# A new front with a PSUM bank for each of batches 0 to 2, and thirteen zero products on TensorE

## The chip, the cores and the metric

The kernel runs on one core of one Trainium2 chip. The metric is the device time in microseconds (us) of one execution. Lower is better.

## What is computed

One transformer block on x of shape (8, 256, 128), that is 8 batches of 256 tokens with 128 channels, all in fp32, with a condition vector of 64 values per batch:

```python
styles = cond @ (affine_w / 8).T + affine_b                # one scale per batch and channel
dcoefs = rsqrt(sum((weight * styles)**2, axis=in) + 1e-8)
y = clip(((x * styles) @ weight.T) * dcoefs + bias, -256, 256)
q, k, v = y @ Wq.T + bq, y @ Wk.T + bk, y @ Wv.T + bv      # 16 heads of 8 channels
q, k = rope(q), rope(k)
att = softmax(causal(q @ k.T / sqrt(8)))                   # 256 x 256 per head and batch
x = x + (att @ v) @ Wo.T + bo
U = cond @ W_dec + b_dec                                   # (129, 30) per batch
param = U @ V                                              # a 128x128 weight and a bias per batch
h = gelu((x @ param[:-1] + param[-1]) @ bin(w1).T + b1)    # bin(w) = mean|w| of a row * sign(w)
out = x + h @ bin(w2).T + b2
```

## The kernel before, in words

Channels lie on the 128 partitions, tokens along the free dimension. Each engine has its own program, written out by hand as a list of calls; the lists are the order of the work, and semaphores join them.

**Front of a batch b.** `modulate(b)` (ScalarE) scales X into XM; `y_product(b)` (TensorE) multiplies with the weight into the PSUM bank PIN; `demodulate(b)` (ScalarE) evicts it to Y1, `clip(b)` (VectorE) to Y. `qk_product(b)` writes q and k into PIN, `take_qk(b)` (ScalarE) evicts them. `v_product(b)` writes v into PIN, `take_v(b)` evicts it to VA. The rope is two sine products, a cosine product and a sum: for batch 0 on VectorE, for batch 1 on both (`cosine(1)` on POOL), for the rest on POOL. The fp32 result is split into three bf16 parts: `part1(b)` on ScalarE, the other two by `split` on POOL (`split_first` on VectorE for batch 0). As all of it passes through the one bank PIN, `y_product(b + 1)` waits for `v_ready`, that is for `take_v(b)`.

**Stack.** `store_parts(b)` (SP queue) writes the parts to DRAM with four DMAs, `stack_rows(b)` reads them back with eight, four for each half of the heads, so that q and k stand six deep on 48 partitions of QS and KS, of which there are three sets (`SLOTS`). The remaining partitions carry the rows of the causal mask, filled once: `set_rows(0)` and `set_rows(1)` on VectorE, `copy_rows` for the third set by two SBUF-to-SBUF DMAs from the first set (78 and 80 partitions of 8 KB), issued on the ACT queue. It waits for `rows_set` 2.

**Maxima and scores.** `scores_for_max(b, n)`, n from 0 to 11, writes score units into one of three banks PSM; `reduce_max` (VectorE) reads each. Per half of the heads `split_max` (VectorE), `turn_max` (TensorE) and `take_max` (ScalarE) bring the negated maxima into NM, and `place_max` (SP) puts them by two small DMAs as two more rows into QS. `scores(b, u)` then writes score units with the maximum already subtracted into one of three banks PST, and `exponent(b, u)` (ScalarE) takes the exponential of each. `pv` multiplies with v into POUT; `take_out`, `turn_out`, `normalise`, `turn_heads`, `take_heads`, `out_product` and `residual` finish the attention, all through POUT.

**Loop.** A turn s of 0 to 6 has twelve units ("tick" in the code). In each, TensorE does `scores_for_max(s + 1, tick)` and `scores(s, tick)`; the front of batch s + 3 and the finish of batch s − 1 are spread over the units. The SP queue has, per turn, `place_max(s, 1)`, `stack_rows(s + 2)`, `place_max(s + 1, 0)`, `store_parts(s + 3)`, and in turn 4 behind these `turn_decoded`, two transfers with a wait between them.

**Decoder and tail.** `decode(0..3)` on TensorE and `take_decoded(0..3)` on ScalarE make U. `mean_magnitudes` (five activations with a sum) and `signs` (two) on ScalarE prepare the binarized weights. Behind the loop a written-out list interleaves batch 7's scores, the decoder's weights and the feed-forward products (`o2_product`, `h_product`, `f_product`).

**Loads.** SP issues CONDAFF, WVEC, X of batch 0, WQKV, ROWSB, ROPE, X of batch 1 (L242 to L248). At the same time the ACT queue issues WDEC (968 KB), the rest of X (768 KB), MATS (128 KB), VDEC (136 KB), W12 and W12N (512 KB each) in `load_bulk`.

Of the kernel before, what the change touches and what calls it, by code (L numbers as in the profile page):

```python
# [31 lines left out]
P = 128  # L32
B = 8
# [23 lines left out]
def build(nc, xT, condaff, wvecs, wqkvT, rope, rowsb, wdec, mats, vdec, w12, w12n, zeros2, outT):  # L57
    with ExitStack() as ctx:
# [22 lines left out]
        W12 = sb("W12", [P, 2, F])  # L81

# [5 lines left out]
        ROOT = sb("ROOT", [P, 2])  # L88
        UDEC = sb("UDEC", [2 * B, UC])
# [26 lines left out]
        W12N = PX[:, 10, :].rearrange("p (s f) -> p s f", s=2)  # L116
        ABS = PX[:, 11, 0:F]
# [9 lines left out]
        FT = sb("FT", [P, 2, 2 * L])  # L127

# [13 lines left out]
        PWB = [PSM[0], PSM[1], PSM[2]]  # L142
        PDEC = [PST[0], PST[1], PST[2], POUT]
# [16 lines left out]
        root_set = sem("root_set")  # L160
        third_set = sem("third_set")
# [79 lines left out]
        def _(sp):  # L241
# [6 lines left out]
            sp.dma_start(X[:, L:2 * L], xT[:, L:2 * L]).then_inc(in_x1, 16)  # L248

# [53 lines left out]
            for s in range(-3, B + 1):  # L303
# [4 lines left out]
                if 0 <= s + 1 < B:  # L308
                    place_max(s + 1, 0)
# [17 lines left out]
        def _(pe):  # L327
            mm = pe.matmul


            pe.wait_ge(in_first, 32)
            mm(PIN[:, 0:B], AFF[:, :], COND[:, :], start=True, stop=True).then_inc(prep_psum, 1)
            pe.wait_ge(prep, 3)
            mm(PSM[0][:, 0:B], WM2[:, :], STY2[:, :], start=True, stop=True).then_inc(prep_psum, 1)

            def y_product(b):
                pe.wait_ge(xm_ready, b + 1)
                if b == 0:
                    pe.wait_ge(prep, 1)
                else:  # L340
                    pe.wait_ge(v_ready, b)
                if b >= SLOTS:
                    pe.wait_ge(m_sb, 2 * (b - SLOTS) + 2)
                mm(PIN[:, 0:L], WM[:, :], XM[:, b % 2, :], start=True, stop=True).then_inc(y_psum, 1)

            def qk_product(b):
# [5 lines left out]
                mm(PIN[:, 0:L], WQKV[:, 0:C], Y[:, b % 2, :], start=True, stop=True)  # L352
                mm(PIN[:, L:2 * L], WQKV[:, C:2 * C], Y[:, b % 2, :], start=True, stop=True) \  # L353
                    .then_inc(qk_psum, 1)

            def v_product(b):
                pe.wait_ge(qk_sb, 2 * (b + 1))
                for t in range(T):
                    m = mm(PIN[:, t * P:(t + 1) * P], Y[:, b % 2, t * P:(t + 1) * P], WQKV[:, 2 * C:],
# [3 lines left out]
            def scores_for_max(b, n):  # L363
# [18 lines left out]
            def turn_max(b, half):  # L382
# [3 lines left out]
                if b == 0 and half == 0:  # L386
                    pe.wait_ge(in_rows, 16)
                    pe.wait_ge(v_ready, SLOTS)
# [808 lines left out]
```

## Time and profile before

| what | value |
|---|---|
| time, median of 3 runs | 188.08 us (186.8 to 188.41) |
| the profiled execution's own time | 186.44 us |
| its span | 184.6 us |
| PE busy, share of the span | 147.9 us, 80% |
| DVE, ACT busy | 102.5 us each, 56% |
| POOL busy | 59.1 us, 32% |
| mean granted TensorE clock | 0.952 |

PE is TensorE, DVE VectorE, ACT ScalarE, POOL GpSimd, SP the queue that issues most DMAs. The span runs from the first to the last event of the core; the time is the span and what the device needs around it. A busy share is a mean over stages with different limits. By fortieths of the span, in tenths busy, and with the granted clock of TensorE:

```profile
PE   0224890099578999999999999579999999999992
DVE  0105794086869488587685985764982502050253
ACT  3103354005799599596895976552875767444230
POOL 7000043206849638568388296050000000000000
PEclk9999998557999999999999999978999999999999
DMA  5980078557127354446382283452000000001013
```

### The profile page before, as it was taken

Reading aid. Unit: us, or ns where it says so; the run is one execution under the profiler, and the core shown is the slowest. Engines: PE = TensorE matmul, PEld = TensorE weight load, DVE = VectorE, ACT = ScalarE, POOL = GpSimd, SP = SyncE. Lnnn points to the kernel's source line nnn. Section 1 sums busy time; section 2 is a strip of 40 time slices with the busy share of each in tenths; the row PEclk is TensorE's granted clock in tenths of the full one; section 3 lists DMA queues with packets and bytes.
Section 4 is the critical chain, followed back from the end, with each engine's and each line's share of the span. In section 5 each row is a group of like instructions: output and inputs, shape, how many; then the busy total and the mean of one; then the engine's idle time right before and its main releaser. Section 6 shows DMA issues by size and latency. Waiting matters only on the chain.

```text
span 184.6 us, 4123 instructions
## 1 busy us (share of the span) xinstructions
PE 147.9 (80%) x1574; PEld 105.6 (57%) x1574; DVE 102.5 (56%) x200; ACT 102.5 (56%) x213; POOL 59.1 (32%) x60
## 2 busy tenths in 40 slices
PE   0224890099578999999999999579999999999992
PEld 0202340076466686886886987476889765454461
DVE  0105794086869488587685985764982502050253
ACT  3103354005799599596895976552875767444230
POOL 7000043206849638568388296050000000000000
PEclk9999998557999999999999999978999999999999
DMA  5980078557127354446382283452000000001013
GB/s 190 384 320 0 0 206 212 164 154 113 51 75 174 90 133 75 118 104 108 91 166 68 80 157 90 83 135 47 5 2 5 2 4 0 0 0 57 0 57 114
DMA packets 14801, 17.69 MB, mean 96 GB/s; under 512 B 2166, under 2 KB 12006, under 8 KB 14612
## 3 DMA queue, kind: packets, MB, share of 16 engines
q1 hardware_dynamic: 13830, 13.05, 28.8%
q10 hardware_dynamic: 952, 4.39, 7.4%
q8 instruction: 12, 0.20, 0.5%
q14 instruction: 7, 0.06, 0.1%
HBM read 10.64 MB, written 5.37 MB: 87 GB/s over the span
## 4 chain that ended last, share of the span: by engine, by line
PE 34%; POOL 28%; issue 18%; DMA 8%; ACT 4%; DVE 4%; SPq 3%; POOLq 0%; ACTq 0%
POOL RS L870 8%; PE PST L555 6%; PE PSM L573 6%; DMA X<-xT 5%; POOL REST L884 4%; POOL PARTS L890 4%; POOL RP L878 4%; POOL RC L863 4%; PE POUT L432 3%; ACT PARTS L689 3%; POOL PARTS L887 2%; PE PIN L543 2%; PE PSM L565 2%; PE PSM L555 2%; PE PST L409 2%
## 5 line engine op out<-in xcount | busy, mean ns | idle before, releaser
L972 DVE TENSOR_REDUCE MX<-PSM 128x2 f32<-128x512 f32 (+1 forms) x96 | 61.5, 683 | 30.0 <-PE PSM L379 29.4
L704 ACT ACTIVATE PX<-PST 128x512 f32<-128x512 f32 x96 | 52.2, 591 | 11.5 <-PE PST L410 8.8
L379 PE MATMUL PSM<-KS,QS 128*128 128x128 bf16 x256 | 35.4, 230 | 9.3 <-DMA KS<-parts 9.1
L379 PEld LDWEIGHTS PSM<-KS,QS 128*128 128x128 bf16 x256 | 22.2, 103 | 12.4 <-DMA KS<-parts 9.5
L863 POOL TENSOR_TENSOR RC<-QK,ROPE 128x512 f32<-128x512 f32 x7 | 9.9, 1417 | 47.6 <-ACT QK L682 47.6
L409 PE MATMUL PST<-QS,KS 128*128 128x128 bf16 x128 | 21.3, 221 | 3.7 <-DMA QS<-NM 2.9
L377 PE MATMUL PSM<-KS,QS 65*128 65x128 bf16 x128 | 22.6, 230 | 0.2 <-DVE MX L972 0.2
L432 PE MATMUL POUT<-PX,VA 128*32 128x256 f32 x256 | 20.4, 391 | 1.9 <-ACT PX L704 1.9
L410 PE MATMUL PST<-QS,KS 65*128 65x128 bf16 x128 | 21.3, 221 | 0.0
L682 ACT ACTIVATE QK<-PIN,WVEC 128x256 f32<-128x256 f32 x16 | 6.7, 470 | 16.6 <-PE PIN L353 16.3
L409 PEld LDWEIGHTS PST<-QS,KS 128*128 128x128 bf16 x128 | 12.3, 99 | 5.8 <-DMA QS<-NM 3.7
L870 POOL TENSOR_TENSOR RS<-QK,ROPE 64x512 f32<-64x512 f32 x12 | 15.3, 1279 | 0.9
L377 PEld LDWEIGHTS PSM<-KS,QS 65*128 65x128 bf16 x128 | 12.9, 103 | 2.5 <-DVE MX L972 1.6
L410 PEld LDWEIGHTS PST<-QS,KS 65*128 65x128 bf16 x128 | 12.6, 98 | 1.2
L415 PE MATMUL PST<-QS,KS 128*128 128x128 bf16 x128 | 12.7, 224 | 0.5 <-ACT PX L704 0.5
L435 PE MATMUL POUT<-PX,VA 128*32 128x128 f32 x256 | 12.8, 273 | 0.0
L730 ACT ACTIVATE NM<-PIN 16x256 bf16<-16x256 bf16 x16 | 5.8, 363 | 12.1 <-PE PIN L392 12.1
L435 PEld LDWEIGHTS POUT<-PX,VA 128*32 128x32 f32 x256 | 8.4, 111 | 5.8 <-issue 0.4
L555 PE MATMUL PST<-PX,SG1F 128*128 128x512 f32 x24 | 11.6, 597 | 0.0
L352 PE MATMUL PIN<-Y,WQKV 128*128 128x256 f32 x16 | 6.8, 512 | 5.8 <-DVE Y L941 5.8
L813 ACT ACTIVATE PX<-PST,WVEC,ALPHA 128x512 f32<-128x512 f32 x12 | 9.0, 777 | 4.0 <-PE PST L555 3.8
L573 PE MATMUL PSM<-PX,SG2F 128*128 128x512 f32 x24 | 11.1, 592 | 0.0
(95 smaller groups left out, 233.3 us busy)
## 6 DMA issues: line engine op xcount, KB each, us to landing
parts<-PARTS SPq DMA_DIRECT2D x32, 128.0 KB, 1.9
KS<-parts SPq DMA_DIRECT2D x16, 128.0 KB, 3.9
QS<-parts SPq DMA_DIRECT2D x16, 128.0 KB, 3.9
QS<-parts SPq DMA_DIRECT2D x16, 64.0 KB, 3.6
KS<-parts SPq DMA_DIRECT2D x16, 64.0 KB, 4.1
PX<-wdec ACTq DMA_DIRECT2D x1, 967.5 KB, 4.9
X<-xT ACTq DMA_DIRECT2D x1, 768.0 KB, 7.0
outT<-PX SPq DMA_DIRECT2D x3, 256.0 KB, 2.5
```

The costliest lines, as they stand in the source:

```text
L377: mm(out[:, at:at + P], QS[s][0:KST, h, q], KS[s][0:KST, h, 0:P], start=True, stop=True)
L379: m = mm(out[:, at:at + P], QS[s][:, h, q], KS[s][:, h, q], start=True, stop=True)
L409: mm(out[:, i * L:i * L + P], KS[s][:, h, 0:P], QS[s][:, h, 0:P], start=True, stop=True)
L410: m = mm(out[:, i * L + P:(i + 1) * L], KS[s][0:KST, h, 0:P], QS[s][0:KST, h, P:L], start=True, stop=True)
L432: mm(POUT[32 * j:32 * j + 32, cols:cols + L], values(b, 0, half, g, j), PX[:, px + g, j * L:(j + 1) * L], start=(g == 0), stop=False, skip ...
L435: m = mm(POUT[32 * j:32 * j + 32, cols + P:cols + L], values(b, 1, half, g, j), PX[:, px + 2, (4 * g + j) * P:(4 * g + j + 1) * P], start= ...
L555: mm(PH[n][:, :], SG1F[:, n * P:(n + 1) * P], O2[:, p % 2, :], start=True, stop=True) \
L573: m = mm(PF[p % 2][:, :], SG2F[:, n * P:(n + 1) * P], HS[p % 2][:, n, :], start=(n == 0), stop=(n == NF - 1))
L704: nc.scalar.activation(PX[:, 6 * (b % 2) + u // 2, 512 * (u % 2):512 * (u % 2) + 512], PST[(12 * b + u) % 3][:, :], ACT.Exp, scale=float(D ...
L863: pool.tensor_tensor(RC[:, :, :], QK[:, :, :], ROPE[:, 0, :].unsqueeze(1).to_broadcast([P, 2, L]), ALU.mult).then_inc(rope_cos, 1)
L870: pool.tensor_tensor(RS[o:o + 64, :, :], QK[a:a + 64, :, :], ROPE[a:a + 64, 1, :].unsqueeze(1).to_broadcast([64, 2, L]), ALU.mult) \
L972: v.tensor_reduce(MX[:, b % 2, t, h0:h0 + nh], PSM[(12 * b + n) % 3][:, :].rearrange("p (h k) -> p h k", h=nh), AX.X, ALU.max) \
```

## The change

**Banks.** `PFRONT = [PIN, PSM[1], PSM[2]] + [PIN] * 5`: the y, q, k and v products of batch 1 go to PSM[1], those of batch 2 to PSM[2]. `y_product(b)` no longer waits for `v_ready` for b of 1 and 2; instead the score units 1 and 2 of batch 0, which use these banks, wait for `take_v(1)` and `take_v(2)`.

**Zero products.** VectorE first sets the bf16 tile WARM (128 x 512) to zero. TensorE multiplies it with its own first 128 columns into POUT, thirteen times: 5 ahead of the first product, 1 behind it, 2 ahead of `y_product(0)`, 2 behind it, 3 ahead of the first score unit. Nothing reads the results.

**Loads.** `load_bulk` is gone. SP issues WDEC and the rest of X behind its own loads. MATS, VDEC, W12, W12N are issued by the ACT queue at the head of turn 1. The first of them is awaited by `turn_out(0)` in unit 3 of that turn. W12N has a tile of its own, ABS lies in FT.

**Front's order.** ScalarE: `demodulate(0)` ahead of `modulate(1)`; `copy_rows` directly behind `take_qk(0)`; the v evictions behind `take_qk(1)` and `part1(1)`. VectorE: `clip(1)` ahead of `rope_sum(0)`, `set_rows(1)` behind `rope_sum(1)`, `clip(2)` ahead of `rope_sum(1)`. The first maxima are placed by the ACT queue (`place_first_max`).

**Later work of ScalarE.** `mean_magnitudes` moves from the front to the head of turn 6, `signs` from unit 7 of turn 0 to unit 5 of turn 5, `modulate(s + 4)` from unit 8 to 11.

**Order in loop and tail.** `turn_out` moves behind `scores_for_max` of its unit, `turn_max(s + 1, 0)` too, `pv(s − 1, 0, 1)` behind the first score unit, `out_product` from unit 6 to 9, `normalise` from unit 3 to 4. In the tail the same calls stand in another order (cut here).

```diff
+        PFRONT = [PIN, PSM[1], PSM[2]] + [PIN] * (B - SLOTS)
...
             sp.dma_start(X[:, L:2 * L], xT[:, L:2 * L]).then_inc(in_x1, 16)
+            sp.dma_start(WDEC[:, :], wdec).then_inc(in_dec, 16)
+            sp.dma_start(X[:, 2 * L:], xT[:, 2 * L:]).then_inc(in_x, 16)
...
-                if 0 <= s + 1 < B:
+                if 0 < s + 1 < B:
                     place_max(s + 1, 0)
...
+            def warm(n):
+                for _ in range(n):
+                    mm(POUT[:, :], WARM[:, 0:P], WARM[:, :], start=True, stop=True)
+
+            pe.wait_ge(warm_set, 1)
+            warm(5)
             pe.wait_ge(in_first, 32)
             mm(PIN[:, 0:B], AFF[:, :], COND[:, :], start=True, stop=True).then_inc(prep_psum, 1)
+            warm(1)
...
-                else:
-                    pe.wait_ge(v_ready, b)
                 if b >= SLOTS:
+                    pe.wait_ge(v_ready, b if b > SLOTS else 1)
                     pe.wait_ge(m_sb, 2 * (b - SLOTS) + 2)
-                mm(PIN[:, 0:L], WM[:, :], XM[:, b % 2, :], start=True, stop=True).then_inc(y_psum, 1)
+                mm(PFRONT[b][:, 0:L], WM[:, :], XM[:, b % 2, :], start=True, stop=True).then_inc(y_psum, 1)
...
+                if b == 0 and n in (1, 2):
+                    pe.wait_ge(v_ready, n + 1)
...
+            warm(2)
             y_product(0)
+            warm(2)
             qk_product(0)
-            v_product(0)
             y_product(1)
             decode(0)
             qk_product(1)
+            y_product(2)
             decode(1)
+            v_product(0)
+            decode(2)
+            qk_product(2)
             v_product(1)
-            decode(2)
-            y_product(2)
+            v_product(2)
+            warm(3)
             scores_for_max(0, 0)
...
             scores_for_max(0, 5)
-            qk_product(2)
             scores_for_max(0, 6)
             scores_for_max(0, 7)
-            v_product(2)
             scores_for_max(0, 8)
             scores_for_max(0, 9)
             scores_for_max(0, 10)
+            scores_for_max(0, 11)
             turn_max(0, 0)
             decode(3)
-            scores_for_max(0, 11)
...
                     if tick == 0 and tail:
                         pv(s - 1, 0, 0)
-                        pv(s - 1, 0, 1)
-                    if tick == 3 and tail:
-                        turn_out(s - 1)
...
-                    if tick == 9:
-                        turn_max(s + 1, 0)
+                    if tick == 9 and tail:
+                        out_product(s - 1)
                     scores_for_max(s + 1, tick)
                     if tick == 0 and tail:
+                        pv(s - 1, 0, 1)
...
+                    if tick == 3 and tail:
+                        turn_out(s - 1)
...
-                    if tick == 6 and tail:
-                        out_product(s - 1)
+                    if tick == 9:
+                        turn_max(s + 1, 0)
                     scores(s, tick)
...
+            def place_first_max(half):
+
+                act.wait_ge(m_sb, half + 1)
+                for part in range(2):
+                    act.dma_start(QS[0][MROW + part:MROW + part + 1, 8 * half:8 * half + 8, :],
+                                  NM[8 * part:8 * part + 8, half, :]).then_inc(m_rows[0][half], 16)
...
             load_root()
-            load_bulk()
             modulate(0)
             demodulation_root()
+            demodulate(0)
             modulate(1)
-            demodulate(0)
             take_qk(0)
-            take_v(0)
+            copy_rows()
             demodulate(1)
+            modulate(2)
             part1(0)
             take_qk(1)
-            modulate(2)
-            copy_rows()
+            demodulate(2)
+            modulate(3)
+            part1(1)
+            take_v(0)
+            take_qk(2)
             take_v(1)
-            mean_magnitudes()
-            part1(1)
-            demodulate(2)
-            take_qk(2)
-            modulate(3)
             take_v(2)
-            take_max(0, 0)
             take_decoded(0)
             take_decoded(1)
             take_decoded(2)
+            take_max(0, 0)
+            place_first_max(0)
             take_decoded(3)
             part1(2)
...
+                    if tick == 0 and s == 1:
+                        load_ffn()
+                    if tick == 0 and s == 6:
+                        mean_magnitudes()
...
+            v.memset(WARM[:, :], 0.0).then_inc(warm_set, 1)
...
             rope_sine(0, 1)
+            clip(1)
             rope_sum(0)
-            clip(1)
             split_first()
-            set_rows(1)
             rope_sine(1, 0)
             rope_sine(1, 1)
+            clip(2)
             rope_sum(1)
+            set_rows(1)
```

## Rows read from the trace of the kernel before

**Rows 1.** Busy time by stretch: start:end, length, each engine (instructions), granted clock, DMA share, GB/s.

```profile
0.00:36.90 36.90, 13.23 (x32) 6.16 (x33) 13.69 (x21) 10.04 (x27) 8.53 (x17) 0.91 0.58 184
26.55:28.57 2.02, 1.21 (x4) 0.30 (x2) 1.96 (x3) 1.98 (x11) 1.29 (x1) 1.00 1.08 243
36.90:48.44 11.54, 9.25 (x65) 6.71 (x65) 9.35 (x18) 3.86 (x10) 5.06 (x4) 0.69 0.52 108
48.44:58.96 10.52, 8.67 (x107) 7.04 (x107) 8.19 (x15) 10.03 (x21) 7.17 (x7) 1.00 0.44 116
71.66:84.39 12.73, 12.31 (x185) 10.15 (x183) 9.54 (x22) 10.07 (x23) 8.05 (x8) 1.00 0.42 97
124.00:181.80 57.80, 56.88 (x485) 36.64 (x483) 24.19 (x50) 30.43 (x53) 0.00 (x0) 0.98 0.08 23
```

The columns of engines are PE, its weight loads, DVE, ACT, POOL.

**Rows 2.** Timeline of the front: start us, us, what, [idle before <-releaser].

```profile
1.16 0.42 SPq L243 DMA_DIRECT2D WVEC<-wvecs  x1
6.98 0.59 PE L332 MATMUL PIN<-CONDAFF 64*128 64x8 f32 x2 [6.98 <-DMA WVEC<-wvecs]
9.07 1.22 PE L344 MATMUL PIN<-XM,WVEC 128*128 128x256 f32 x2
13.96 0.51 ACT L666 ACTIVATE XM<-X,STY 128x256 f32<-128x256 f32 x1 [4.55 <-DMA X<-xT]
21.33 1.89 PE L467 MATMUL PST<-PX,CONDAFF 128*16 128x512 f32 x2
27.06 0.70 PE L344 MATMUL PIN<-XM,WVEC 128*128 128x256 f32 x2
```

**Rows 3.** DMA issues: what, queue, KB each, median us from issue to landing.

```profile
CONDAFF<-condaff SPq DMA_DIRECT2D x1, 72.0 KB, 2.3
WVEC<-wvecs SPq DMA_DIRECT2D x1, 69.5 KB, 5.8
```

**Rows 4.** Timeline around stack 0: the copies, its first row DMA, its first score unit.

```profile
24.66 0.94 ACTq L654 DMA_DIRECT2D QS<-QS  x1
25.64 0.58 ACTq L655 DMA_DIRECT2D KS<-KS  x1
26.27 0.34 SPq L280 DMA_DIRECT2D QS<-parts  x1
36.90 1.03 PE L379 MATMUL PSM<-KS,QS 128*128 128x128 bf16 x8 [9.14 <-DMA KS<-parts]
```

**Rows 5.** Instructions on the tile KS: ns min/median/max, first and last start.

```profile
L281 SPq DMA_DIRECT2D KS<-parts x16: 406/420/3572, 26.6 to 122.7; - x16
...
DMA to landing us min/median/max: 2.8/3.9/4.7
```

**Rows 6.** DMA queues from 26.2 to 32.0: packets, MB, share of 16 engines.

```profile
q10 hardware_dynamic: 167, 1.19, 85.6%
```

**Rows 7.** Timeline of VectorE and ScalarE in the front.

```profile
18.41 0.69 DVE L957 TENSOR_TENSOR RS<-QK,ROPE 64x512 f32<-64x512 f32 x1 [0.90 <-ACT QK L682]
21.91 0.62 ACT L689 ACTIVATE PARTS<-RP 128x512 bf16<-128x512 f32 x1
26.74 2.36 DVE L957 TENSOR_TENSOR RS<-QK,ROPE 64x512 f32<-64x512 f32 x2
```

**Rows 8.** Timeline: first maxima and scores, stack 2, ScalarE's places, the longest later wait.

```profile
45.62 1.48 SPq L290 DMA_DIRECT2D QS<-NM  x2
48.65 0.23 PE L409 MATMUL PST<-QS,KS 128*128 128x128 bf16 x1
55.75 0.42 SPq L283 DMA_DIRECT2D KS<-parts  x1
56.06 0.62 ACT L735 ACTIVATE SG1F<-W 128x512 f32<-128x512 f32 x1
62.66 0.37 ACT L730 ACTIVATE NM<-PIN 16x256 bf16<-16x256 bf16 x1 [1.69 <-PE PIN L392]
121.16 0.23 PE L409 MATMUL PST<-QS,KS 128*128 128x128 bf16 x1 [2.90 <-DMA QS<-NM]
```

More of the change, by code:

```diff
@@ L351, in qk_product @@
                     pe.wait_ge(m_sb, 2 * (b - SLOTS) + 2)
[L352 to L353 removed]
+                mm(PFRONT[b][:, 0:L], WQKV[:, 0:C], Y[:, b % 2, :], start=True, stop=True)
+                mm(PFRONT[b][:, L:2 * L], WQKV[:, C:2 * C], Y[:, b % 2, :], start=True, stop=True) \
                     .then_inc(qk_psum, 1)
@@ L591, in _ @@
             scores(B - 1, 5)
-            scores(B - 1, 6)
             o2_product(0)
             turn_heads(B - 2)
+            scores(B - 1, 6)
             scores(B - 1, 7)
             scores(B - 1, 8)
-            scores(B - 1, 9)
             out_product(B - 2)
             o2_product(1)
+            scores(B - 1, 9)
             h_product(0, 0)
-            pv(B - 1, 0, 0)
             scores(B - 1, 10)
             scores(B - 1, 11)
-            o2_product(2)
+            pv(B - 1, 0, 0)
             pv(B - 1, 0, 1)
@@ L622, in _ @@
             o2_product(3)
+            f_product(0, 1)
+            h_product(2, 1)
+            f_product(0, 2)
+            h_product(2, 2)
             f_product(0, 3)
-            h_product(2, 1)
-            h_product(2, 2)
+            f_product(1, 0)
             h_product(2, 3)
@@ L643, in _, with copy_rows, load_ffn @@
         def _(act):
-            def load_bulk():
-                act.dma_start(WDEC[:, :], wdec).then_inc(in_dec, 16)
-                act.dma_start(X[:, 2 * L:], xT[:, 2 * L:]).then_inc(in_x, 16)
+            def copy_rows():
+                act.wait_ge(rows_set, 2)
+                act.dma_start(QS[2][MROW + 2:, :, :], QS[0][MROW + 2:, :, :]).then_inc(third_set, 16)
+                act.dma_start(KS[2][MROW:, :, :], KS[0][MROW:, :, :]).then_inc(third_set, 16)
+            def load_ffn():
                 act.dma_start(MATS[:, :], mats).then_inc(in_mats, 16)
@@ L673, in demodulate @@
                 wait(act, y_ready, b)
-                nc.scalar.activation(Y1[:, :], PIN[:, 0:L], ACT.Identity, scale=DCO[:, b:b + 1],
+                nc.scalar.activation(Y1[:, :], PFRONT[b][:, 0:L], ACT.Identity, scale=DCO[:, b:b + 1],
                                      bias=VEC[:, V_BIAS:V_BIAS + 1]).then_inc(y1_ready, 1)
@@ L681, in take_qk @@
                 for i, v in ((0, V_BQ), (1, V_BK)):
-                    nc.scalar.activation(QK[:, i, :], PIN[:, i * L:(i + 1) * L], ACT.Identity,
+                    nc.scalar.activation(QK[:, i, :], PFRONT[b][:, i * L:(i + 1) * L], ACT.Identity,
                                          bias=VEC[:, v:v + 1]).then_inc(qk_sb, 1)
@@ L793, in _ @@
                         take_qk(s + 3)
+                    if tick == 5 and s == 5:
+                        signs()
                     if tick == 5 and tail:
@@ L797, in _ @@
                         take_v(s + 3)
-                    if tick == 7 and s == 0:
-                        signs()
-                    if tick == 8 and s + 4 < B:
-                        modulate(s + 4)
                     if tick == 9:
                         take_max(s + 1, 0)
+                    if tick == 11 and s + 4 < B:
+                        modulate(s + 4)
                     if tick == 11 and front:
@@ L1054, in _ @@
                         clip(s + 3)
-                    if tick == 3 and tail:
+                    if tick == 4 and tail:
                         normalise(s - 1)
```

43 lines of the change are left out of this document (19 added, 24 removed).

## The prediction

> **What bounds the kernel now.** I read the busy time by stage first, because the diff touches a front, a loop and a tail, whose limits differ [rows 1]. In the first 36.90 us TensorE works 13.23 us and no engine much more: nothing is saturated, so this stretch is a chain of waits. Then come the twelve score units for batch 0's maxima (11.54 us) and the loop's first turn (10.52 us, ScalarE busy 10.03 of them). From the second turn on TensorE works 12.31 of 12.73 us, in the tail 56.88 of 57.80. The reordered lists issue the same products, so better order can win at most 0.42 us a turn and 0.92 us in the tail.
>
> So the question is when the loop starts. The timeline of the front shows four waits. (a) The first product starts at 6.98, when the weights WVEC land [rows 2]. WVEC took 5.8 us from issue to landing; CONDAFF, of the same size and one place ahead of it, took 2.3 [rows 3]. Beside them the ACT queue has put six bulk loads. (b) Batch 0's y product is done at 10.3 (9.07 + 1.22), but ScalarE evicts it behind batch 1's modulation, which waits 4.55 us for its X and starts at 13.96 [rows 2]. (c) Batches 1 and 2 follow one another through one PSUM bank. (d) Stack 0's rows are issued from 26.27 on, and its scores start at 36.90, TensorE having waited 9.14 us [rows 4]: a row issue takes 0.42 us in the middle and 3.57 at worst [rows 5]. From 26.2 to 32.0 the ACT queue, that is `copy_rows` issued at 24.66 and 25.64, moved 1.19 MB and held the DMA engines 85.6% of the time [rows 4, 6].
>
> **The front, term by term.** *Loads.* On SP, with no bulk beside it, WVEC is issued at 1.16 and lands, with CONDAFF's 2.3 us, near 3.5 [rows 2, 3]. The five zero products ahead of the first product are bf16 with 512 columns; eight bf16 products of 128 columns took 1.03 us at the slow clock [rows 4], less 0.2 for the last one's way out, so some 0.43 us for four times the columns. VectorE's fill of the tile has no row; between 0.1 and 0.7 us (the sine's 0.69 [rows 7] as the larger), it is out by 1.5 and the five by 3.7. First product: 3.7 instead of 6.98. The y product started 2.09 behind it, so 5.8; two zero products stand directly ahead, 6.5 with the second product's tail. It ends near 7.4, its length lying between 0.70 and 1.22, the two durations in [rows 2].
>
> *Batch 0.* `demodulate(0)` now stands ahead of `modulate(1)`: 7.4, plus 0.55 and 0.29 for eviction and clip as an estimate by ScalarE's 0.51 for the same tile [rows 2] and VectorE's 0.69 for twice of it [rows 7], so 8.3; q and k until 9.8, at the slow clock 10.4. VectorE fills the rows of both stacks' first pair meanwhile, until 10.8. Then four operations of 0.69 and a clip, 3.1: `part1(0)` at 14.0. Before, it ran at 21.91 [rows 7]. `copy_rows` occupies ScalarE's queue 0.94 + 0.58 us [rows 4] from 10.8, ahead of `demodulate(1)`; it is covered by VectorE's 3.1, since only the clip of batch 1 in its last third waits for that. Uncovered it would cost those 1.5 us.
>
> *Stack 0.* Its first row was issued 4.36 us after `part1(0)` (21.91 to 26.27 [rows 4, 7]): 18.4 now. But `copy_rows`, issued at 10.8 and flowing some 1.5 us later as before, moves about 1.3 MB at 205 GB/s (1.19 MB in 5.8 us): until 18.6. Where it met the rows it will now meet batch 0's stores, and I add 1.1 us: 19.5. Without that traffic the fourth row DMA is issued 3 × 0.46 later and lands 3.9 us after that [rows 5]: 24.8. **Term one: 36.9 − 24.8 = 12.1 us.** What is late next is VectorE and the eviction of batch 2's v: batch 1's sine parts (2.36 us beside POOL [rows 7]), clip, sum and the second row fill, 5.8 us behind batch 0's split, end near 22.3, and the last v near 23.5, as the three banks no longer chain. That margin is 1 us, no more.
>
> The Trainium skill, DMA: Bandwidth & Descriptors (queues, rings and completion order), says that every DMA engine takes the queues in turn, a whole packet at a time; by that rule the stores' small packets are done only when the copy's large ones are, and the sum by it is the same 19.5. The 85.6% in [rows 6] agree.
>
> *First maxima to first scores.* The exp scores began 11.75 us after stack 0 (48.65 [rows 8]), behind batch 2's products at a granted 0.69 [rows 1] and behind the maxima's DMA, 3.03 us from its issue at 45.62. Now: nine reductions of 0.65 as an estimate from VectorE's 9.35 us in that stretch less its other work, 0.65 ahead of the first, 1.1 for split, turn and eviction, 3.0 for the DMA: 10.6. **Term two: 1.1.** That DMA goes out on the ACT queue, 1.48 us; behind it wait the decoder's last eviction and `part1(2)`. *First turn.* ScalarE's 10.03 us of work in 10.52 lose the signs, 1.2 [rows 1, 8]. But stack 2's half is issued until 55.75 and lands 3.9 later, 59.65, when turn 1 has just begun (58.96 [rows 1, 5, 8]): it becomes the bound. **Term three: 0.3.**
>
> **What is given back.** Four load issues at the head of turn 1 take about 2.3 us of ScalarE's queue (each like the two in [rows 4]); ScalarE idled 1.69 us there [rows 8]. Their 1.3 MB meets the stores of batch 3 and the maxima's small DMA. Ends 0 and 2, taken 0.7. The magnitudes, 1.98 us [rows 1], move from ScalarE's idle front into turn 6, into the same idle time, the signs into turn 5: ends 0 and 1.5, taken 0.4. Order of loop and tail: it can win 6 × 0.42 + 0.92 = 3.4; a new wait could cost as much as the longest there is, 2.90. Taken 0, near the turn that has little to give. That wait, 2.90 us at 121.16 for the maxima's rows [rows 8], stands behind the decoder's transfers in SP's queue, whose order stays, and so does the wait.
>
> Sum: 12.1 + 1.1 + 0.3 − 0.7 − 0.4 = 12.4. The profiled execution took 186.44 us, hence 174.0; it lies 1.64 under the median of 188.08, and with half of that put back the forecast is **174.8 us**.
>
> **Rivals.** *A, the front finds another bound (18%).* Copy and stores collide as copy and rows did: the half stack took 10.6 us beside it (26.27 to 36.90) against 5.3 alone. With that the stack is there at 30 and the time 180. For it: both still share the engines. Against: more than half of the copy is over when the first store goes out.
>
> *B, the zero products hold TensorE back (10%).* If the clock stays low, the two in front of y cost 0.9 us and y, q and k run at 1.2 GHz, some 1.5 us more than at 2.4 in total for batch 0: with the same for batch 1, 2 to 3 us, 177.5. For it: the y product takes 1.22 us at 9.07 and 0.70 only at 27.06, after a denser stretch in which the decoder's pair still took 1.89 at 21.33 [rows 2], though the granted clock reads 0.91 over the whole front [rows 1]. In TensorE: Matmul & The Clock Gate (the HAM clock gate) the Trainium skill calls the lower level the default, which activity releases; that zeros count as activity no row here shows.
>
> *C, new waits in the loop, slower than before (3%).* Its place is the PSUM tile POUT: `out_product` moves from unit 6 to 9, directly ahead of the residual, behind which VectorE's reductions wait, and TensorE behind these. If each of the six turns lost more than 12.4 / 6 = 2.1 us, the gain is gone; at 2.6 us the kernel takes 191. Against: VectorE works 9.54 of 12.73 us [rows 1], and three PSUM tiles lie between it and TensorE.
>
> *D, more than forecast (12%).* The copy costs nothing, the order wins its 3.4 in part: 171.5. *E, no gain (2%)*: loads and stack come no earlier, for a reason that the profile doesn't show: 187.
>
> **The numbers.** The forecast, 173 to 177, has 55%. From 171 to 180 the range takes in D's centre, B, and A up to its centre; with it 0.8 is held. A measurement of this kernel tells 1% from no change: faster by more 0.95 (A, B, D and the forecast), within 0.02 (E), slower 0.03 (C).
>
> **What would show it.** The first product at about 3.7, `part1(0)` near 14, stack 0's first row DMA near 19.5 with no issue of 3 us behind it, the first score unit at 24 to 26, the exp scores 10.6 later, turns of 12.7. First scores after 29: A. A y product of 1.2 us behind the zero products: B. Turns over 14: C. The forecast is wrong in its own step if v's eviction, not the stack, releases the third score unit late by over 2 us.

## The result, and the profile after

The changed kernel took **178.81 us** in the median of four runs (176.22 to 182.74), the kernel before 188.25 (186.8 to 189.22). The ratio is 0.941 with a 95% interval from 0.928 to 0.954: 4.6 to 7.2% faster. The medians take in disturbed runs at a lower granted clock, as the profiled one of the change is, and the ratio leaves them out; by it the change takes 177.2. The profiled execution took 179.74 us, against 186.44 before.

The head of its page with the busy times, and the granted clock in 40 slices of the span:

```profile
span 177.9 us, 4147 instructions
PE 156.2 (88%) x1586; PEld 110.7 (62%) x1587; DVE 102.9 (58%) x201; ACT 103.8 (58%) x213; POOL 59.2 (33%) x60
PEclk9999975558999999999999998589996999999999
```

Busy time by stretch (columns as in [rows 1]): the front, batch 0's maxima, turns 0 to 2, turns 4 to 6, the tail, turn 5 behind its long wait at a low clock, and two short stretches of the tail, the second at a low clock. A turn begins here with its first product P·V (POUT from PX and VA), turn 0 with the first exp scores:

```profile
0.00:25.85 25.85, 17.47 (x52) 8.50 (x54) 15.02 (x23) 11.18 (x24) 9.38 (x18) 0.98 0.73 206
25.85:36.38 10.53, 9.27 (x58) 5.07 (x59) 8.44 (x17) 1.64 (x4) 4.81 (x5) 0.50 0.64 135
36.38:46.51 10.13, 10.13 (x105) 9.04 (x105) 6.56 (x14) 8.39 (x18) 5.75 (x6) 0.73 0.54 127
46.51:60.67 14.16, 12.48 (x185) 10.05 (x183) 10.47 (x21) 10.35 (x23) 9.39 (x9) 1.00 0.62 172
60.67:73.84 13.17, 12.17 (x184) 10.12 (x182) 9.44 (x21) 10.07 (x23) 7.31 (x8) 1.00 0.66 129
86.57:99.30 12.73, 12.30 (x185) 10.06 (x183) 9.64 (x21) 10.18 (x23) 8.05 (x8) 1.00 0.46 113
99.30:116.92 17.62, 13.48 (x174) 10.77 (x172) 10.09 (x21) 9.88 (x20) 6.48 (x5) 0.81 0.39 92
116.92:127.98 11.06, 10.52 (x174) 8.57 (x173) 8.45 (x19) 9.40 (x26) 0.00 (x0) 1.00 0.01 3
127.98:177.90 49.92, 46.07 (x302) 28.45 (x300) 15.18 (x31) 22.49 (x36) 0.00 (x0) 0.97 0.06 22
110.74:116.92 6.18, 6.18 (x48) 5.23 (x48) 3.50 (x6) 3.36 (x6) 1.65 (x1) 0.51 0.56 133
131.00:134.00 3.00, 3.00 (x34) 2.76 (x32) 0.51 (x1) 1.88 (x4) 0.00 (x0) 0.99 0.00 0
134.00:138.00 4.00, 4.00 (x27) 3.58 (x26) 1.91 (x6) 2.27 (x6) 0.00 (x0) 0.58 0.01 2
```

The same of the kernel before, for turn 1, turn 5, turn 5 behind its long wait, and the tail:

```profile
58.96:71.66 12.70, 12.36 (x184) 10.14 (x183) 9.03 (x20) 10.22 (x23) 7.85 (x8) 1.00 0.55 119
109.83:125.28 15.45, 11.94 (x174) 9.54 (x173) 10.16 (x22) 8.61 (x18) 6.36 (x5) 0.92 0.46 104
121.16:125.28 4.12, 4.12 (x46) 3.71 (x47) 3.29 (x6) 3.00 (x6) 1.76 (x1) 0.68 0.75 168
136.34:184.60 48.26, 44.72 (x302) 26.95 (x300) 15.44 (x32) 22.25 (x36) 0.00 (x0) 0.99 0.06 23
```

The front, 36.90 us before, is 25.85 now, and the lead grows to 12.45 us at the start of turn 1 (46.51 against 58.96). Then it shrinks: turns 1 and 2 last 14.16 and 13.17 against 12.70 and 12.73, turn 5 17.62 against 15.45, the tail 49.92 against 48.26. At the end 6.7 us are left. TensorE's busy time grew by 8.3 us, of which the 12 recorded zero products are 5.59, in time in which it was idle before. The rest is about what turn 5 (13.48 against 11.94) and the tail (46.07 against 44.72) gained at a lower clock.

The front's timeline in the changed kernel, cut to its milestones (start, duration, what, idle before and releaser):

```profile
1.19 2.31 PE L337 MATMUL POUT<-WARM 128*128 128x512 bf16 x5 [1.19 <-DVE WARM L942]
3.43 0.59 PE L342 MATMUL PIN<-CONDAFF 64*128 64x8 f32 x2
6.09 1.06 PE L354 MATMUL PIN<-XM,WVEC 128*128 128x256 f32 x2
14.40 0.63 ACT L702 ACTIVATE PARTS<-RP 128x512 bf16<-128x512 f32 x1 [0.32 <-DVE RP L989]
16.25 1.64 DVE L1035 TENSOR_TENSOR PARTS<-REST,PARTS 128x512 bf16<-128x512 f32 x1
20.88 0.34 SPq L285 DMA_DIRECT2D QS<-parts  x1
25.85 1.04 PE L391 MATMUL PSM<-KS,QS 128*128 128x128 bf16 x8 [2.52 <-DMA KS<-parts]
36.38 0.29 PE L421 MATMUL PST<-QS,KS 128*128 128x128 bf16 x1 [0.29 <-DMA QS<-NM]
```

First product 3.43 (6.98 before), batch 0's y done at 7.15, `part1(0)` 14.40 (21.91), first row DMA 20.88 (26.27), first score unit 25.85 (36.90), exp scores 36.38 (48.65). Up to `part1(0)` the forecast holds within half a microsecond; from there to the first row it takes 6.48 us, where it was 4.36 before and I had put 5.5.

### The profile page after: what moved, and what is told of

Read it like the earlier page. It is cut to its first block, busy times and chain, and to the rows that moved or that the text cites. A ratio compares the mean times of both kernels' runs of the same rounds, so it can differ in the third digit from the quotient of the medians.

```text
span 177.9 us, 4147 instructions
## 1 busy us (share of the span) xinstructions
PE 156.2 (88%) x1586; PEld 110.7 (62%) x1587; DVE 102.9 (58%) x201; ACT 103.8 (58%) x213; POOL 59.2 (33%) x60
## 3 DMA queue, kind: packets, MB, share of 16 engines
q1 hardware_dynamic: 14086, 14.82, 33.2%
## 4 chain that ended last, share of the span: by engine, by line
PE 42%; POOL 21%; issue 12%; DMA 10%; ACT 4%; DVE 4%; SPq 3%; ACTq 1%; POOLq 0%; DVEq 0%
PE PST L570 6%; PE PSM L588 6%; POOL RS L893 6%; DMA QS<-NM 5%; POOL REST L907 4%; POOL PARTS L913 4%; PE PSM L391 4%; PE POUT L444 3%; POOL RC L886 3%; POOL RP L901 3%; ACT PARTS L702 3%; PE PSM L389 2%; PE PIN L558 2%; POOL PARTS L910 2%; DMA KS<-parts 2%
## 5 line engine op out<-in xcount | busy, mean ns | idle before, releaser
L391 PE MATMUL PSM<-KS,QS 128*128 128x128 bf16 x256 | 37.8, 239 | 4.5 <-DMA KS<-parts 4.4
L391 PEld LDWEIGHTS PSM<-KS,QS 128*128 128x128 bf16 x256 | 23.2, 107 | 9.6 <-DMA KS<-parts 6.6
L421 PE MATMUL PST<-QS,KS 128*128 128x128 bf16 x128 | 22.8, 232 | 4.7 <-DMA QS<-NM 4.7
L389 PE MATMUL PSM<-KS,QS 65*128 65x128 bf16 x128 | 23.9, 238 | 0.0
L422 PE MATMUL PST<-QS,KS 65*128 65x128 bf16 x128 | 22.8, 233 | 0.0
L886 POOL TENSOR_TENSOR RC<-QK,ROPE 128x512 f32<-128x512 f32 x7 | 9.0, 1287 | 31.4 <-ACT QK L695 31.4
L389 PEld LDWEIGHTS PSM<-KS,QS 65*128 65x128 bf16 x128 | 13.6, 107 | 2.1 <-DVE MX L996 1.7
L422 PEld LDWEIGHTS PST<-QS,KS 65*128 65x128 bf16 x128 | 13.3, 104 | 1.0 <-issue 0.3
L427 PE MATMUL PST<-QS,KS 128*128 128x128 bf16 x128 | 13.1, 230 | 0.0
L907 POOL TENSOR_TENSOR REST<-RP,PARTS 128x512 f32<-128x512 f32 x7 | 8.3, 1192 | 12.9 <-ACT PARTS L702 12.9
L1094 DVE TENSOR_SCALAR PX<-PIN,BB 128x256 f32<-128x256 f32 x8 | 3.5, 480 | 10.8 <-PE PIN L558 10.8
```

What stands on the lines that cost most here:

```text
L389: mm(out[:, at:at + P], QS[s][0:KST, h, q], KS[s][0:KST, h, 0:P], start=True, stop=True)
L391: m = mm(out[:, at:at + P], QS[s][:, h, q], KS[s][:, h, q], start=True, stop=True)
L421: mm(out[:, i * L:i * L + P], KS[s][:, h, 0:P], QS[s][:, h, 0:P], start=True, stop=True)
L422: m = mm(out[:, i * L + P:(i + 1) * L], KS[s][0:KST, h, 0:P], QS[s][0:KST, h, P:L], start=True, stop=True)
L907: pool.tensor_tensor(REST[:, :, :], RP[:, b % 2, :, :], PARTS[:, b % 2, 0, :, :], ALU.subtract) \
```

## The experiments

Shifts from one run of a kernel to the next are large here: the four runs of the change, with the granted clocks of their profiles, are 176.22 (0.951), 177.87 (0.932), 179.74 (0.923) and 182.74 (0.896). The points in time in a trace tell parts of the change apart better than the total does. They shift too: with the copy in its new place, the first score unit stands at 25.85 to 27.61 in the nine profiles of the change and its variants, so one profile's difference of under a microsecond or two shows little. First the change again, and three edits of its front.

**The changed kernel, unedited** (`a0_change`).

> The changed kernel itself, for a second profile beside its variants. The first profile took 179.74 us, with granted clock 0.923, though its front ran as forecast (first score unit 25.85, exp scores 36.38). Theory 1 (the clock): the gap between 179.74 and a shift of 12 us is time at the low clock behind the stall at 110.74 and once in the tail with TensorE busy, which varies from run to run: a profile of this chip with fewer low stretches takes 176 to 177, with the same starts up to turn 2. Rival (the order of the tail costs 1.7 us by itself): the tail from pv of turn 6 to the end is 49.9 us again at a granted clock of 0.99.

Measured: 179.78 us (176.06 to 184.73, six runs). In its profile (span 181.3) the first score unit stands at 27.52, not 25.85. The timeline shows what is late, and the tail by stretch what isn't:

```profile
15.95 0.51 ACT L679 ACTIVATE XM<-X,STY 128x256 f32<-128x256 f32 x1 [2.81 <-DMA X<-xT]
16.36 0.61 ACT L702 ACTIVATE PARTS<-RP 128x512 bf16<-128x512 f32 x1
132.98:181.30 48.32, 44.52 (x302) 26.90 (x300) 14.90 (x31) 22.50 (x36) 0.00 (x0) 1.00 0.06 23
```

The rest of X, which now stands last in SP's list, landed 11.5 us after its issue (at 4.47) instead of 9.1. ScalarE's `modulate(2)`, one place ahead of `part1(0)`, waits for it, and `part1(0)` starts at 16.36. My expectation of the same starts missed by this; the forecast had no term for it. The expected 176 to 177 us came in one of the six runs (176.06, clock 0.941), not in the profiled one (184.73, 0.915). The tail takes 48.32 us at a clock of 1.00 with the same instructions, so the new order of the tail can run as fast as the old one, and the low clock (0.58 from 134 to 138) is the larger part of what the first profile lost there. But it comes with the new order, as the tails of all profiles show. Here are two, with the new list (`g4_all`, below) and with the old (`e5_before_both`, below):

```profile
121.84:171.40 49.56, 46.09 (x302) 28.35 (x300) 15.60 (x32) 22.50 (x36) 0.00 (x0) 0.97 0.06 22
128.97:177.30 48.33, 44.73 (x302) 26.95 (x300) 15.45 (x32) 22.32 (x36) 0.00 (x0) 1.00 0.06 23
```

Of the ten profiles with the new list, seven (the first of the change, `e1_no_zero`, `e2_one_bank`, `f4_more_zero`, `f5_copy_late`, `g3_modulate`, `g4_all`) have a granted clock of 0.57 or 0.58 from 6 to 10 us into the tail, and tails of 49.5 to 49.9 us. The other three, and all four with the old list, have 1.00 there and tails of 48.2 to 48.3 us. No run takes the tail's list alone.

**No zero products** (`e1_no_zero`).

```diff
-            pe.wait_ge(warm_set, 1)
-            warm(5)
             pe.wait_ge(in_first, 32)
...
-            warm(1)
...
-            warm(2)
             y_product(0)
-            warm(2)
             qk_product(0)
...
-            warm(3)
             scores_for_max(0, 0)
```

> The change without its thirteen zero products and without the tile's fill. Theory 1 (the products lift the clock in the front): the matmuls up to about 20 us run at the low clock, q and k of batch 1 (0.70 and 0.59 us with the products) take 1.2 and 1.06, but the two products ahead of y no longer stand in the path (0.9 us won): the first score unit within 0.7 us of 25.85, the time the same within 1 us. Rival (they carry the change): first score unit 2 us later or more, time 2 to 3 us above the changed kernel.

```profile
5.63 1.22 PE L351 MATMUL PIN<-XM,WVEC 128*128 128x256 f32 x2
13.70 1.22 PE L359 MATMUL PSM<-Y,WQKV 128*128 128x256 f32 x2
```

Measured: 179.34 us, ratio 0.954 (0.947 to 0.961); first unit 26.57. Without the zeros y starts 0.46 sooner. Q and k of batch 1 run at the low clock: 1.22 us for the first pair, where the first profile of the change has 0.70; but its second profile has 1.22 too (at 14.16), with the zeros. Neither reaches the end: `part1(0)` is at 16.02, set by X, for which ScalarE waits 2.76 us. The medians of this kernel and the unedited one lie 0.4 us apart and the intervals of the ratios overlap, so a gain of the 13 products is not shown, nor that they hold anything back.

**All front products through one bank** (`e2_one_bank`): `PFRONT = [PIN] * B`, and v of each batch taken ahead of the next batch's y, as before.

> The change with the y, q, k and v products of all batches in one bank again, so that v of a batch is taken before the next batch's y product; loads, zero products and all later order as in the change. Theory 1 (banks are a small part): stack 0 depends on batch 0 alone, so it stays near 26 us; take_v(0) adds 0.4 us ahead of batch 1; the first score unit and the exp scores within 1 us of 25.85 and 36.38, the time within 1 us. Rival (the banks carry the front): v of batch 2 comes out after the stack, the exp scores 3 us later or more, the time 3 us above the change.

Measured: 179.35 us, ratio 0.939 (0.930 to 0.948); first unit 27.11, exp scores 37.98. These are the unedited kernel's times. The banks earn nothing here that can be measured.

**Sixteen zero products ahead of the first scores instead of three** (`f4_more_zero`): `warm(3)` becomes `warm(16)`.

> The change with 16 instead of 3 zero products ahead of the first score unit, so that TensorE is busy up to the stack's landing. In the change the clock fell to 0.67 at 24 to 26 us and stayed at 0.50 until 41, with 2.5 us of idle ahead of the first unit. Theory 1 (the low clock of turn 0 costs 1 us): the granted clock stays at 1.00 from 24 to 41, exp scores at about 36.0, q and k of batch 3 0.9 us earlier, and turn 1 begins 0.5 to 1 us sooner: 1 us won. Rival (VectorE and the DMAs set these stages, not TensorE): exp scores and turn 1 within 0.3 us of the change, no gain, or 1 us lost if the products outlast the stack's landing.

```profile
25.00:28.00 3.00, 3.00 (x20) 1.56 (x19) 0.12 (x1) 1.17 (x3) 2.92 (x3) 1.00 0.95 168
28.00:32.00 4.00, 2.73 (x31) 1.66 (x29) 3.96 (x7) 0.00 (x0) 3.77 (x4) 0.92 0.56 162
32.00:36.00 4.00, 4.00 (x23) 1.73 (x22) 3.90 (x10) 0.37 (x1) 0.09 (x1) 0.50 0.72 135
```

Measured: 178.34 us, ratio 0.945 (0.938 to 0.952). The clock holds at 1.00 until the sixteen are through and falls during the score units, in which TensorE waits for VectorE's reductions; the exp scores come 9.89 us behind the stack, turn 0 takes 9.51 (10.53 and 10.13 in the change). But the first unit starts only at 27.61, directly behind the zeros. The last of its rows was issued at 23.34 and landed 3.4 us later, so the sixteen held TensorE some 0.9 us by this estimate, as the rival said, and the ratio is not told apart from the change's.

Then the kernel before with one part of the change each.

**Before, with the loads of the change alone** (`e3_before_loads`).

```diff
+            sp.dma_start(WDEC[:, :], wdec).then_inc(in_dec, 16)
+            sp.dma_start(X[:, 2 * L:], xT[:, 2 * L:]).then_inc(in_x, 16)
...
-            load_bulk()
             modulate(0)
...
+                    if tick == 0 and s == 1:
+                        load_bulk()
+                    if tick == 0 and s == 6:
+                        mean_magnitudes()
+                    if tick == 5 and s == 5:
+                        signs()
```

Here `load_bulk` holds only the four later loads. The magnitudes and signs come along to turns 6 and 5, as they need the later weights.

> The kernel before with the change's loads alone: WDEC and the rest of X on SP behind its own loads, the other four at the head of turn 1, magnitudes in turn 6, signs in turn 5. Theory 1 (waits in series): the first product starts 3.4 us earlier and X of batch 1 lands near 7 us instead of 13.9, so that batch 0's eviction no longer waits: part1(0) at about 15.5 instead of 21.91, first score unit near 30 to 31 (the copy still meets the rows), and 1.5 us go back in turns 1 and 2: 183 us. Rival (the loads are hidden): within 1 us of before.

**Before, with ScalarE's order alone** (`e4_before_order`), and **both together** (`e5_before_both`):

```diff
             modulate(0)
             demodulation_root()
-            modulate(1)
             demodulate(0)
+            modulate(1)
             take_qk(0)
+            copy_rows()
...
             modulate(2)
-            copy_rows()
```

> The kernel before with two moves on ScalarE alone: the eviction of batch 0 ahead of the modulation of batch 1, and copy_rows directly behind take_qk(0). Theory 1: batch 0's product, ready at 10.3, is evicted at once, q and k still wait for their weights (which landed at 10.3): part1(0) about 4 us earlier, and the copy is over when the rows are issued, which saves 4 to 5 us at the stack: first score unit at 28 to 29, time 180. Rival (batch 1 follows late, since its X lands only at 13.9, and it bounds stack 1): the first score unit moves, but the exp scores only by half of it: 184.

> The kernel before with the loads of e3_before_loads and the two moves of e4_before_order together; one bank, no zero products, the old lists of loop and tail. Theory 1 (these two carry the change): first score unit at 25 to 27, time 177 to 179, the same as the change within 1.5 us. Rival (banks, zero products and the new lists carry a good part): 3 us or more above the change.

The first score unit in the timelines of the three, in this order (one row of each kernel):

```profile
31.65 1.04 PE L381 MATMUL PSM<-KS,QS 128*128 128x128 bf16 x8 [8.36 <-DMA KS<-parts]
```

```profile
30.57 1.03 PE L379 MATMUL PSM<-KS,QS 128*128 128x128 bf16 x8 [5.02 <-DMA KS<-parts]
```

```profile
26.86 1.03 PE L381 MATMUL PSM<-KS,QS 128*128 128x128 bf16 x8 [5.41 <-DMA KS<-parts]
```

Against 36.90 the loads alone win 5.25 us, the order alone 6.33, both 10.04 of the change's 11.05. They overlap by 1.5, of which 0.9 lie ahead of `part1(0)` (16.91, 18.94 and 14.82 in the three, 21.91 before): batch 0's y is held up by either. Medians and ratios are 185.26 us and 0.982 (0.975 to 0.989), 181.93 and 0.963 (0.956 to 0.971), 179.41 and 0.949 (0.941 to 0.957). The first two are some 2 us slower than I expected. **Both together are not told apart from the whole change** (0.941, from 0.928). The loads and one order of ScalarE's list carry it. This is so although the first unit of the combined kernel comes 1.0 us later: with the old lists it loses less from turn 5 on, as shown further down.

**The copy of the constant rows out of the way** (`f5_copy_late`): in the change, `copy_rows()` goes behind `part1(2)`.

> The change with copy_rows issued behind part1(2), near 35.8 us, instead of behind take_qk(0). It tests the term of the sum for the collision of the copy with batch 0's stores, sized 1.1 us, measured 2.1 (14.40 to 20.88 where it was 4.36 before). Theory 1: without the copy the first row DMA goes out 4.3 to 4.5 us behind part1(0), near 18.5, and the first score unit comes at 23.7; the copy then meets the rows of batch 2, due at turn 1, and gives back 2 to 4 us there: the time 1 to 2 us above the change. Rival (something else holds the stores): the first row DMA stays at 20.5 or later.

Measured: 180.21 us, ratio 0.956 (0.949 to 0.962). The front does gain: `part1(0)` 13.89, first row 19.22, first unit 23.89.

```profile
44.30 0.23 PE L421 MATMUL PST<-QS,KS 128*128 128x128 bf16 x1 [2.67 <-DMA QS<-NM]
```

It is given back at once. The issue of batch 2's last stores, at 36.18, now takes 5.27 us beside the copy; the rows of the maxima go out behind it at 41.50, and TensorE waits 2.67 us for them. Turn 0 takes 13.55 us instead of 10.13. The rival, a first row at 20.5 or later, fell. From `part1(0)` to the row it is 5.33 us, not the expected 4.3 to 4.5, and 0.95 of that is VectorE's slower last split, below. The time is 1.4 us above the change's median, as expected. What the run shows best is the split of the 6.48 us between `part1(0)` and the first row, below.

**`modulate(2)` behind `part1(0)` and `take_qk(1)`** (`g3_modulate`).

```diff
             demodulate(1)
-            modulate(2)
             part1(0)
             take_qk(1)
+            modulate(2)
```

> The change with the modulation of batch 2 behind part1(0) and take_qk(1) on ScalarE instead of ahead of them. In four of five profiles of the change and its variants with the early copy it waited 1.2 to 2.8 us for the rest of X and part1(0) began at 16.0 instead of 14.4. Theory 1 (the late X holds stack 0): part1(0) at 14.3 to 14.5 whatever X does, first row DMA near 20.5, first score unit near 25.5, and the time 1.0 to 1.6 us under the change's runs with a late X. Rival (the copy bounds the stores anyway): part1(0) is earlier, but the first row DMA stays at 21.5 to 22.5, as the copy ends when it ends: no gain.

Measured: 178.84 us, ratio 0.946 (0.938 to 0.952). `part1(0)` runs at 14.21 and `modulate(2)` at 16.65, so X is out of the way, and yet the first row is issued at 22.56 and the stack is there at 27.28. The rival came true. The DMA queues from 16 to 18 us, first of this kernel, then of the one without the copy:

```profile
q10 hardware_dynamic: 52, 0.37, 88.7%
q1 hardware_dynamic: 36, 0.02, 3.5%
```

```profile
q1 hardware_dynamic: 544, 0.26, 45.2%
```

The columns are packets, MB and the share of the 16 engines. Queue 10 is ScalarE's, with the copy; queue 1 is SP's, with batch 0's stores. In the same two microseconds the stores get 36 packets beside the copy and 544 without it. In DMA: Bandwidth & Descriptors (queues, rings and completion order) the Trainium skill says that a DMA engine drains a whole packet from one queue before it turns to the next; the trace agrees, with similar counts (52 and 36) and some 18 times the bytes for the queue of large packets.

**The four late loads one per turn** (`f1_spread`): `load_ffn(n)` issues one load at the head of each of turns 1 to 4.

> The change with its four late loads issued one a turn, at the head of turns 1 to 4 (MATS, VDEC, W12, W12N), instead of together in turn 1. Theory 1 (their 1.3 MB cost the waits of turns 1 and 2): in turn 1 the stores of batch 3 land 2 us behind their last issue instead of 4.2, the waits of 0.55 us for the maxima's rows and of 1.00 us for stack 3 go, and turns 1 and 2 together take 25.8 us instead of 27.3: 1.5 us won; the 512 KB loads in turns 3 and 4 cost at most 0.5 of it. Rival (the colder clock of turn 0 makes them): turns 1 and 2 stay at 27 or more.

```profile
46.62:60.06 13.44, 12.31 (x185) 10.05 (x183) 10.36 (x21) 10.23 (x23) 8.68 (x9) 1.00 0.47 119
60.06:72.80 12.74, 12.31 (x185) 10.06 (x183) 9.65 (x21) 10.19 (x23) 8.06 (x8) 1.00 0.51 113
```

Measured: 177.9 us, ratio 0.936 (0.930 to 0.943). Turns 1 and 2 take 26.18 us instead of 27.33, against 25.43 before. By this pair 1.15 of the 1.90 us lost there are the loads' own, but the size is uncertain. The two turns take 26.55 to 30.35 us in the eight profiles of the change and its variants that issue all four loads in turn 1 (30.35 in the unedited kernel's second), and 26.17 and 26.18 in the two that spread them. With the old lists they take 28.9 with the loads in turn 1 (`e3_before_loads`) and 25.05 without (`e4_before_order`).

**The decoder's store a turn earlier, its turned loads a turn later** (`f2_decoded`).

```diff
-            def turn_decoded():
+            def store_decoded():
                 sp.wait_ge(dec_sb, N_DEC)
                 sp.dma_start(SCRU, UDEC[:, :]).then_inc(dec_scratch, 16)
+
+            def turn_decoded():
                 sp.wait_ge(dec_scratch, 16)
...
-                if s == B - 4:
+                if s == B - 5:
+                    store_decoded()
+                if s == B - 3:
                     turn_decoded()
```

> The change with the decoder's two transfers apart on SP: the store behind turn 3's entries, the two loads behind turn 5's, so that SP never waits between them. Theory 1 (the wait of 3.5 us in turn 5, and the low clock behind it, are the price of that SP wait): TensorE's longest wait in turn 5 is under 0.5 us, the granted clock stays at 1.00 through turns 5 and 6, turn 5 takes 13 us instead of 17.6, and the time falls by 4 to 5 us, to about 174. Rival (the maxima's rows are late by themselves, behind batch 7's stores): the wait shrinks by 1 us only and turn 5 takes 16 or more.

Measured: **173.07 us** (171.79 to 175.43), ratio 0.918 (0.913 to 0.924). Turn 5 of the change as SP's and TensorE's timeline have it, then turn 5 of this kernel by stretch:

```profile
104.77 0.46 SPq L301 DMA_DIRECT2D decoded<-UDEC  x1
107.38 0.81 SPq L304 DMA_DIRECT2D UT<-decoded  x2
108.23 1.33 SPq L295 DMA_DIRECT2D QS<-NM  x2
110.74 0.29 PE L421 MATMUL PST<-QS,KS 128*128 128x128 bf16 x1 [3.52 <-DMA QS<-NM]
```

```profile
101.72:113.45 11.73, 10.90 (x174) 8.51 (x172) 9.03 (x20) 9.09 (x20) 4.13 (x4) 1.00 0.51 113
```

SP issues the decoder's store, stands 2.6 us until it has landed (104.77 to 107.38), issues the loads that read it back, and only then the two rows for which TensorE waits. Taken apart, turn 5 takes 11.73 us instead of 17.62 and the clock stays at 1.00. Of the 5.9 us, 3.5 are the wait itself; the rest is for the most part the clock behind it (0.51 from 110.74 to 116.92). The kernel before has this loss too: its turn 5 takes 15.45 us, 3.7 more than here.

**All three, with ten zero products ahead of the first scores** (`g4_all`): the edits of `g3_modulate`, `f1_spread` and `f2_decoded`, and `warm(10)` for `warm(3)`.

> The three edits together, loads spread, decoder's transfers apart, modulation of batch 2 behind part1(0), and 10 instead of 3 zero products ahead of the first score unit. If the gains add (1.0 to 1.5, 4 to 5, 1 and 0.5 to 1): 171 to 173 us, faster than both kernels by 3% and 8%. If the freed time is taken by the next wait (stack 2 or 3, or ScalarE in turn 0), 174 to 175.

Measured: **172.83 us** (171.43 to 176.27), ratio 0.915 (0.910 to 0.920), 8 to 9% under the kernel before and faster than the change. Turn 5 takes 11.72 us. Nearly all of what it wins over the change is `f2_decoded`'s; the two are not told apart. The first unit stands at 26.33: the front's 26 to 27 us didn't yield to `modulate(2)`'s new place.

## Why the prediction was right, and where it missed

Direction and range held; the likeliest figure was too low, by 4.0 us against the median and 2.4 against the ratio's 177.2. In the profiled pair I had put the savings at 12.4 us, and 6.7 came.

- **Loads and order, up to `part1(0)`: right.** First product 3.43 (forecast 3.7), y done 7.15 (7.4), q and k done 10.33 (10.4), `part1(0)` 14.40 (14.0). The three experiments on the kernel before show that these two parts do carry the change.
- **The stack: mechanism right, one term missing.** From `part1(0)` to the first row, 6.48 us against 4.36 before. I had 1.1 us for the copy. It measured about that: VectorE's last split ended at 17.89 and the row was issued 2.99 us later, against 1.84 before (24.43 to 26.27) and 1.85 without the copy (17.37 to 19.22). The other 0.95 is that split itself, 1.64 us at 16.25 where it took 0.69 before: POOL now works beside it, as in [rows 7], and it takes 1.64 without the copy too. Term one came out at 11.05, not 12.1. The last v was out at 23.10 (forecast near 23.5), 2.7 us ahead of the first unit, so this margin held.
- **Missing from the sum: the rest of X.** Moved to the end of SP's list, it lands 9.1 to 11.5 us after its issue, ahead of an operation that precedes `part1(0)`. In the profile of the change that cost 0.42 us; in five of the later profiles `part1(0)` stood at 16.0 to 16.5. With it out of the way (`g3_modulate`) the copy took its place: from the last split's end, 16.75, the first row took 5.81 us, 3.96 more than without the copy. So rival A held in part: copy and stores do share the engines and bound the first row, at 20.9 to 22.7 whichever of the two is late, and not at A's 30 for the stack. The argument put against A was a misreading: by the forecast's own figures the copy flows from 12.3 to 18.6 and the first store goes out near 14.7, when well under half of it is over.
- **Terms two and three: sizes right, one bound wrong.** 1.22 and 0.18 us measured (forecast 1.1 and 0.3). Term two moves between profiles: from the first unit to the exp scores it is 9.9 to 12.0 us in the change and its variants. Term three was to be bound by stack 2; in fact TensorE was busy 10.13 of the turn's 10.13 us, at a clock of 0.73, so its size was luck.
- **Loads in turn 1: mis-sized.** 0.7 taken between ends of 0 and 2; turns 1 and 2 lost 1.90, and more in some profiles. 1.15 is the loads', by `f1_spread`. What `f1_spread` leaves, 0.75, has one row to it: in turn 1 TensorE waits 1.13 us for exponentials, as in the change, and 0.24 in the kernel before. Just ahead of them ScalarE waits 1.22 us for POOL's sum, to do `part1(3)`. That the clock of 0.73 in turn 0 makes batch 3, and so this, late is argued, not shown.
- **Magnitudes and signs: 0.4 taken, none measured.** Turn 6 takes 11.06 us, as before. The signs, and what else moves with them, let TensorE reach the wait of turn 5 later by 0.9 us (9.31 us into the turn in `e3_before_loads` and `e5_before_both`, 8.42 before); the wait hides it.
- **The wait in turn 5 and the order of the loop: taken at 0, it cost.** The forecast said that the wait stays, as SP's order stays. Its end does: TensorE is released 11.32 us into the turn before, 11.44 in the change. What changed is TensorE's side. With the loop's new order it arrives sooner (7.9 us into the turn, 8.42 before), because 0.5 us of its work now stand behind the wait, and so it waits 3.52 us where it was 2.90. The longer wait itself costs nothing, as it ends at the same point. The loss is behind it: 6.18 us from the release to the turn's end, 4.12 before, at a clock of 0.51 where it was 0.68. That stretch takes 5.0 to 6.2 us in the eight profiles with the new lists and SP's old order, and 4.1 to 5.2 in the four with the old lists; how much of it is the 0.5 us that moved and how much the longer time at the low clock isn't separated by a run. I had named the bound of a new wait (2.90) and then taken 0 because the turn in the middle has little to give; the turn with the wait was another one. For the same reason "at most 0.42 us a turn", read from turn 2, was wrong for turn 5: `f2_decoded` takes it to 11.73 us, from 15.45 in the kernel before.
- **Order of the tail: taken at 0, mostly 1.2 to 1.7.** The new list meets a low clock in seven of ten profiles, the old one in none of four. From turn 5 to the end, the eight profiles with the new lists and SP's old order take 75.9 to 78.6 us and the four with the old lists 74.8 to 76.1. The medians of the two groups are 77.8 and 75.2. So the new lists of loop and tail win nothing that these profiles show, and seem to cost some 2.6 us there. That is argued, not shown: the kernels differ in the front too, and no run takes the lists alone.
- **B** saw its sign, a y product of 1.06 us, but without the zeros it takes 1.22, so they are not the cause. **C** was wrong: turns 3 and 4 take 12.73 us as before. Two turns do show its sign, over 14 us, but turn 1 (14.16) in part by the loads and turn 5 (17.62) by the decoder's transfers, not by POUT. Banks and zero products, the two parts that the change is named for, are worth nothing that these runs can measure.

The changed items add up: 12.45 us to the start of turn 1, less 1.90, less 2.17, less 1.66 for the tail, is 6.7.

## To carry to other kernels

When a front gets shorter, list every engine's first wait in the later stages again: here 5.7 of the 12.45 us won were given back, 2.17 of them in one turn far behind the change, and splitting one store from its read-back in SP's queue was worth more (0.941 to 0.918) than any edit of the changed front. Read the turn with the longest wait, and not only one from the middle, before you say what an order can win or lose. A longer wait that ends at the same point costs nothing by itself; look at what then stands behind it. A queue in which one transfer waits for another's landing should hold nothing urgent behind it. A copy in large packets should not run while small ones on the critical path are stored; but it needs a place where nothing waits, and the later one tried here gave the gain back.

## What the runs showed of the hardware

- **The clock falls with TensorE busy.** Behind the 3.52 us wait it is 0.51, as one would read from TensorE: Matmul & The Clock Gate (HAM oscillation) in the Trainium skill, which tells of an array throttled again after a DMA wait. But the change's 134 to 138 us have a clock of 0.58 with TensorE busy 4.00 of 4.00 us, and 3.00 of 3.00 in the stretch ahead of them, still at 0.99; the same instructions kept 1.00 in the next profile of the same kernel. With this list of the tail it fell in seven of ten profiles, with the old list in none of four; why, these runs leave open.
- **One load, two landings.** The rest of X needed 9.1 us from issue to landing in one profile of the change and 11.5 in another.
- **VectorE beside POOL.** The subtraction at 16.25 took 1.64 us with POOL's product running from 15.97 to 17.34, and 0.69 alone. It ended 0.55 us behind POOL's end, so it did little before that. SBUF — State Buffer (who interferes with whom) in the Trainium skill has a VectorE instruction with two SBUF inputs contend with a POOL instruction that reads SBUF, as both do here; the trace agrees.
